# Other places in the instruction order for projections, norms and gathers of a four-stage attention and expert kernel

**Trace summary.** One profiled execution on the slowest core, in us unless ns is written; L12 is line 12 of the kernel. 1 busy time (PEld: TensorE's weight loads), 2 busy tenths in 40 slices (PEclk: granted clock), 3 DMA queues, 4 the chain that ended last, 5 costly groups with the idle time before them and its releaser, 6 DMA issues.

```text
span 885.6 us, 15999 instructions
## 1 busy us (share of the span) xinstructions
PE 712.5 (80%) x5896; PEld 539.8 (61%) x5896; DVE 482.5 (54%) x1207; ACT 363.1 (41%) x671; POOL 232.9 (26%) x312
## 2 busy tenths in 40 slices
PE   3657889889977778885699999994587887788898
PEld 2535666656645555554598889993465565456775
DVE  3347578777676687755222212222386677745575
ACT  1416465555553463450223232220335456544323
POOL 2404243333331231121212111102525344332000
PEclk9769899999998899995799999998668999976999
DMA  4968566865533535333764666631558463051202
GB/s 158 121 91 178 83 98 90 113 93 83 89 65 63 73 62 132 124 142 131 270 245 112 234 179 199 179 115 48 95 64 139 62 97 50 27 238 70 97 13 84
DMA packets 59305, 101.96 MB, mean 115 GB/s; under 512 B 7187, under 2 KB 49619, under 8 KB 54069
## 3 DMA queue, kind: packets, MB, share of 16 engines
q1 hardware_dynamic: 57357, 95.83, 48.3%
q0 software_dynamic: 1872, 5.11, 2.8%
HBM read 55.38 MB, written 7.21 MB: 71 GB/s over the span
## 4 chain that ended last, share of the span: by engine, by line
PE 55%; DVE 16%; DMA 7%; issue 6%; ACT 6%; POOL 5%; SPq 4%; ACTq 0%; DVEq 0%; POOLq 0%
PE U L860 9%; PE PS L849 9%; PE MB L679 7%; PE MB L776 6%; DVE nma L1209 4%; PE U L752 3%; PE MB L932 3%; SPq L1629 3%; PE MB L695 3%; PE PS L734 2%; PE MB L711 2%; DMA QKa<-mTa 2%; PE MB L942 2%; DVE st L1163 2%; DVE nmb L1209 2%
## 5 line engine op out<-in xcount | busy, mean ns | idle before, releaser
L1209 DVE TENSOR_REDUCE nma<-MB 128x2 f32<-128x512 f32 (+1 forms) x192 | 122.4, 672 | 49.1 <-PE MB L711 48.8
L1034 ACT ACTIVATE Pa<-PS 128x1024 f32<-128x1024 f32 (+1 forms) x96 | 97.9, 1023 | 68.7 <-PE PS L734 67.1
L711 PE MATMUL MB<-QKa 99*128 99x120 bf16 (+1 forms) x512 | 74.3, 259 | 41.3 <-DVE nma L1209 25.6
L849 PE MATMUL PS<-mzT,mw 128*128 128x128 f32 x736 | 88.0, 279 | 3.7 <-DMA mw<-in_mw 2.9
L849 PEld LDWEIGHTS PS<-mzT,mw 128*128 128x128 f32 x736 | 85.9, 196 | 4.6 <-DMA mw<-in_mw 4.6
L860 PE MATMUL U<-mw,mdT 128*128 x368 | 83.6, 381 | 5.0 <-DVE mdT L1381 2.3
L711 PEld LDWEIGHTS MB<-QKa 99*128 99x128 bf16 x512 | 39.6, 104 | 73.1 <-DVE nma L1209 37.5
L1389 DVE TENSOR_TENSOR yt<-U,mb 128x256 f32<-128x256 f32 x23 | 9.8, 425 | 129.2 <-PE U L860 129.2
L860 PEld LDWEIGHTS U<-mw,mdT 128*128 128x128 f32 x368 | 68.3, 191 | 14.1 <-issue 5.9
L734 PE MATMUL PS<-QKa 101*128 101x256 bf16 (+1 forms) x384 | 59.5, 279 | 8.3 <-DMA QKa<-mTa 8.3
L1471 POOL TENSOR_TENSOR mv<-mv,vec 128x2 f32<-128x2 f32 (+1 forms) x40 | 30.8, 771 | 132.0 <-DVE mv L1168 89.1
(11 more groups left out here) (203 smaller groups left out, 1324.7 us busy)
## 6 DMA issues: line engine op xcount, KB each, us to landing
mw<-in_mw SPq DMA_DIRECT2D x31, 1024.0 KB, 5.8
QKa<-spa SPq DMA_DIRECT2D x144, 128.0 KB, 4.7
Qb<-spb SPq DMA_DIRECT2D x48, 128.0 KB, 4.8
Oa<-Uba SPq DMA_DIRECT2D x16, 256.0 KB, 3.1
v<-in_v SPq DMA_DIRECT2D x1, 4096.0 KB, 13.5
v<-in_v SPq DMA_DIRECT2D x4, 1024.0 KB, 11.5
W<-in_W SPq DMA_DIRECT2D x3, 1280.0 KB, 7.1
yb<-yt SPq DMA_DIRECT2D x23, 128.0 KB, 1.7
```

The source lines that it names most:

```text
L711: i = e.matmul(b[:, keys * j:keys * j + keys], Q[0:99, h0 + j, 128 * qt:128 * qt + 128], K[0:99, h0 + j, 0:keys], start=True, stop=True)
L849: i = e.matmul(ps[:, 128 * f:128 * f + 128], w[:, k, 128 * f:128 * f + 128], zz[:, k, :], start=k == 0, stop=k == 1)
L1034: e.activation(p[0:keys, :], ps[0:keys, :], ACT.Exp, scale=0.25).then_inc(sems["exp"], 1)
L1209: e.tensor_reduce(A.nm[qt][:, h0:h0 + heads], b[:, 0:heads * keys].rearrange("p (h s) -> p h s", h=heads), AX.X, ALU.max, negate=True).the ...
```

**Old kernel.**

- profiled execution, its own time: 887.47 us
- its span: 885.6 us
- TensorE matmul busy: 712.5 us (80%)
- VectorE busy: 482.5 us (54%)
- ScalarE busy: 363.1 us (41%)
- GpSimd busy: 232.9 us (26%)
- chain that ended last: PE, DVE, DMA, issue, ACT, POOL: 55, 16, 7, 6, 6, 5%

**Computes.**

```python
x = x + cross_attention_0(layernorm(x), ctx, tau, delta)      # 8 batches of 256 rows, 120 keys, 16 heads of 16
# second stage, on h = layernorm(x); its result is added to x
h = h + self_attention(layernorm(h) * g1 + b1)                # 256 keys
h2 = layernorm(h) * g2 + b2
idx = argmax(h2 @ gate_w + gate_b)                            # one of 8 experts for each of 2048 rows
moe = (relu(h2 @ w1[idx] + b1[idx]) @ w2[idx] + b2[idx])
x = x + (h + moe)
x = x + cross_attention_1(layernorm(x), ctx, tau, delta)
# last stage: groups of 32 rows, 128 small experts, each takes the row with the largest logit of a group
perm = (logits == max(logits))
x = x + perm^T (relu(perm x W1 + b1) W2 + b2)
```

**Patch.** It moves steps in the list and nothing else. In the self attention the output projection "p2" comes 0.1 of a unit earlier, and the steps behind it (addition, norm, gate, slot table) 0.13 to 0.03 earlier. In the second cross attention "p1" comes at 1.8 for 1.9 and "p2" at 2.03 for 2.05. The gathers "bg" of batches 3 to 7 now stand 0.85 of a unit ahead of their addition: at -1.8, -0.8, 0.2, 1.2 and 2.2, where they stood at -3.6, -3.3, -3.2, 0.35 and 1.2; those of batches 0 to 2 and all additions keep their times.

```diff
-T_PROJECT = ((1.44, 1.5, 2.1, 2.56), (1.28, 1.33, 1.6, 1.82), (1.35, 1.4, 1.9, 2.05))
+T_PROJECT = ((1.44, 1.5, 2.1, 2.56), (1.28, 1.33, 1.6, 1.72), (1.35, 1.4, 1.8, 2.03))
-T_AFTER = (1.88, 2.07, 2.25, 2.4, 2.63, 2.88)
+T_AFTER = (1.75, 2.0, 2.2, 2.35, 2.6, 2.85)
-T_BEFORE = (-4.8, -4.6, -3.9, -3.6, -3.3, -3.2, 0.35, 1.2)
-T_ADD = -3.95
+T_BEFORE = (-4.8, -3.95)
 T_SUM = {1: -3.57, 2: -3.8}
...
-    others = [([T_BEFORE[b], (0, 0.2, 0.9, b)[min(b, 3)] + T_SUM.get(b, T_ADD)], [[("bg", b)], [("ba", b)]])
+    others = [([(0, 0.2, 0.9, b)[min(b, 3)] + t for t in (T_BEFORE[0], T_SUM.get(b, T_BEFORE[1]))], [[("bg", b)], [("ba", b)]])
               for b in range(NB)]
```

**After the run.** The kernel now needs 0.53% more time.

The kernel with the change takes 892.16 us (median of 17 runs, 888.04 to 898.2) against 888.32 us (17 runs) of the kernel before: ratio 1.0053, 95% interval 1.0032 to 1.0075. It is slower by half a per cent. Every ratio here is taken over fast runs and is not the plain quotient of the two medians beside it. Two large effects of opposite sign are behind that small number. The main cause of the slowdown is the move of the gathers: with them alone put back the kernel took 880.54 us.

What follows compares the result with a forecast made beforehand. It held that no single engine bounds the touched stretches, the chain of waits hopping between four engines. From 887.5 us: 1 off, 0 to 1 off, about 1 on, 0 to 1 off, less about 1.3, so 886.2 us, range 880 to 890.5.

Steps and rivals of the forecast that it cites:

- The end of the self attention gains 0.7 to 1 us: End of self attention: output projection of the batch before the last starts about 1.6 us sooner; path gains 0.7 to 1 us.
- the steady batches 0 to 1 us: Steady batches: small shifts in the order of steps take 0 to 1 us off.
- do not move: End of self attention: the last batch hangs on its own softmax sums, which stay in place, so the gain is not 1.6 us.
- the 0.4 us expected from the table sum: Last batch of self attention: its norm stood behind a table sum that now comes after it, some 0.4 us.
- The gathers taken out ahead of the first split free little: Start of second cross attention: six gathers of 0.95 us leave, but the split's input was only just ready; 0 to 1 us off.
- Two pairs go to where GpSimd is idle: free: Second cross attention: two gather pairs land in GpSimd idle time, for instance 5.20 us ahead of 642.62 us, at no cost.
- A third pair costs 0 to 2.3 us: First three units of second cross attention: a third unit gets a gather pair, costing 0 to 2.3 us, about 1 us summed.
- The 1.02 and 0.96 us: Second cross attention: read as two units' gather pairs already on the chain of waits, at 1.02 and 0.96 us.
- The sum: Whole kernel: the gains and the third unit's cost together take about 1.3 us off 887.5 us, giving 886.2 us.
- The strongest way to the other side: Slower case: third pair between query split halves, 2.3 us, and TensorE stalls in eight batches, 3.2 us, giving 893 us.

**Why the prediction was wrong.**

It forecast 886.2 us, slightly faster, range up to 890.5; the measured 892.16 us lies outside. The step that failed is the price of moving the indirect DMA gathers on GpSimd: the forecast had two pairs of them free and a third pair at 0 to 2.3 us, and the move cost 13.2 us. That is the main cause of the slowdown. With the self attention reordered and the gathers as before the kernel took 877.85 us; with the gathers moved as well, and nothing else, 891.08 us. A second step failed the other way: the self attention's reordering, priced at 0.7 to 2 us, alone wins 14.0 us (877.85 against 891.8 us of the kernel before in the same session; taken out of the whole change it was worth 7.7 us, 899.85 against 892.16 us, across sessions). The earlier sums matmul of the second cross attention adds 2.7 us by the medians (880.54 against 877.85 us, four runs each, which overlap). The whole change measured 3.8 us slower (892.16 against 888.32 us); the three parts, -14.0, +13.2 and +2.7 us, add to 1.9 us, and the difference lies inside the scatter of the runs. The signs of the two large parts are sure, their sizes only to several us: from the other side, the gathers and the sums matmul without the self attention's reordering cost 8.1 us (899.85 against 891.8 us), and -14.0 and +8.1 us do not add to the measured +3.8.

- **"The end of the self attention gains 0.7 to 1 us; the steady batches 0 to 1 us."** Wrong in both. The end was priced by a last batch whose softmax sums "do not move". They did: their reciprocal came to stand on VectorE behind the gate's work of the batch before, started 5.3 us behind the last value product for 3.8 us, and from that product to the last residual sum it took 14.1 us for 12.5. Only the 0.4 us expected from the table sum came, as 0.3 us: the norm started 0.7 us behind the last residual sum, before 1.1 us. The steady batches were called near neutral, and they won 16.8 us (163.4 to 146.6 us from the sum ahead of the self attention to the last value product), so that the self attention won 15.0 us in sum. In the kernel before TensorE waited 16.0 us for row maxima while VectorE did the gate's rank, then did the value matmuls and the projection while VectorE waited; and its granted clock fell to 0.50 behind such a gap, where eight value matmuls took 3.44 us for 1.99. With the projection two half-steps earlier two batches took 26.4 and 26.6 us at clock 1.00 where 34 us each at 0.90 and 0.85 stood. Of the 15.0 us, 9.0 us were faster matmuls and 6.0 us less idle time.
- **"The gathers taken out ahead of the first split free little."** Right: the first split started 16.7 us after the first gather, before 16.8 us, though six gathers were ahead of it less.
- **"Two pairs go to where GpSimd is idle: free."** Wrong, and a part of the loss. One pair stood between the halves of a query split, whose starts went from 1.89 to 3.61 us apart, and VectorE waited 1.19 us for its data. With the two pairs put back, and the later three left at their new places, the query split of the fourth batch came 48.9 us after the first gather for 54.3, the stretch from the first gather to the first residual sum shrank from 86.6 to 81.7 us, and the kernel took 888.0 for 891.08 us (these runs overlap). The idle time seen in the row was ahead of the split; the list position was behind its first half.
- **"A third pair costs 0 to 2.3 us."** The size was wrong. The 1.02 and 0.96 us that it read from the chain of waits are the two gathers of one pair; the other pair (677.08 us) was not on that chain. Beside the third pair in the units, the first of them came to stand ahead of a norm: VectorE waited 2.82 us for the norm, TensorE 2.58 us for VectorE, and in the kernel with all gathers moved the key split came 67.2 us after the first gather instead of 57.1. With the three late pairs behind the norm (and their additions a step later) it came at 60.9 us and the kernel took 886.79 us. Each wait was priced by the gathers' own time, not by the queue behind them. What each of the three pairs costs by itself stays open.
- **The sum.** With the middle of each range its terms give about 1.0 us off, not 1.3, so 886.5 us; nothing hangs on it.
- **The strongest way to the other side** came to 893 us, near the measured 892.16 us, by luck: it was made of 2.3 us for a pair between the halves of a split and 3.2 us for stalls of TensorE, 0.4 us in each of eight batches. Pairs did stand between the halves and later steps did follow late, but the gathers cost 13.2 us. In the self attention the stalls were there and larger, 11.6 us in seven waits, and yet this part is the one that wins, as the larger waits for maxima went with it. In the second cross attention the projection did not move in the list at all.
- **The earlier sums matmul** was not in the sum at all. It changed nothing in the stretch from the first gather to the first residual sum (76.2 us with it, 76.4 before), but all three kernels with it ran the 21 us behind the last residual sum at a granted clock of 0.57, all five without it at 0.80, which is 3.4 us. How it leads to the lower clock was not tried.

**What to carry to other kernels.**

In a list that all in-order engines share, price a moved step by what then stands behind it on its own engine: with three pairs of gathers (2.3 us each) ahead of a norm of 0.7 us the kernel took 4.3 us more than with them behind it, their additions one step later. Idle time on an engine is of use only at the exact place in its queue where it idles; look at which instruction would be the neighbour. And a projection or any TensorE work that needs no VectorE belongs where VectorE is busy with something else; look for pairs of stretches in which the two wait for each other in turn.

**What was not expected of the hardware.**

- The same work in two orders ran at two clocks: batches with idle gaps of up to 2.4 us had a granted clock of 0.85 to 0.90, with gaps of at most 1.7 us it was 1.00. The length of the last gap does not settle it, as the clock also fell to 0.50 behind a gap of 1.35 us and stayed at 1.00 behind one of 1.66 us. Of the 7.5 us saved per batch 3.4 were idle time and 4.1 were matmuls that ran faster.
- The same small difference of order gave a granted clock of 0.57 or 0.80 in a stretch of 21 us in every one of eight kernels; up to the first small-expert matmul it took 24.8 or 21.4 us.
- The same order of the second cross attention took 201.6 us from the first gather to the small experts in one profile and 208.6 us in another (the kernel before, and the one with the self attention reordered alone); in the slower TensorE waited 3.1 us for the DMA that brings the row maxima, in the faster 1.0 us. So a difference of a few us between single profiles proves nothing by itself, and ten or more runs of one kernel spread over 5 to 16 us.
